# Second sequence's output projection as fp32 products, taps by channel half, new orders of work

## The edit

FULL_ATT goes from 1 to 2, so that the output projection of the first two sequences, not of the first alone, is made of fp32 products of y2 and wo_f; the splits of y2 for the second sequence go. ScalarE's evacuations and last taps of the convolutions are steps of one channel half each, no longer loops over both. The projections signal once per channel half. The order of the steps in each engine's loop is another, the loads' too. In the listing the old order is kept for PE; for SP, ACT, DVE and POOL only the new one is shown, in the lines marked + and the unmarked ones.

```diff
@@ -25,7 +25,7 @@
-FULL_QKV, FULL_TRANSFORM, FULL_ATT, FULL_HID = 2, 1, 1, 1
+FULL_QKV, FULL_TRANSFORM, FULL_ATT, FULL_HID = 2, 1, 2, 1
 def program(nc, uT, u, wqkvT, woT, w1, w2, ssmT, drow, bo_in, b2, cols_in, rw_in, tables_in, out):
...
@@ -304,7 +304,7 @@
                         last = product(out_ap, [(wqkv_hi[:, m, es[k]], wqkv_lo[:, m, es[k]], u_hi[s % 2][:, k, :],
                                                  u_lo[s % 2][:, k, :]) for k in range(KD)],
                                        late=(u_lo_done, s + 1 - FULL_QKV) if e == 0 else None)
-                last.then_inc(qkv_ready[m], 1)
+                    last.then_inc(qkv_ready[m], 1)
...
@@ -477,37 +477,37 @@
             pe.wait_ge(zeroed, 1)
             keep_warm(Y, 9)
             for i in range(-3, 9):
+                at(i - 1, down_lo, 0, 2)
+                at(i, ffn_up_first)
+                at(i - 1, down_lo, 0, 3)
+                at(i + 1, inverse)
                 if i == -2:
                     filters(0)
-                at(i, ffn_up_first)
-                at(i - 1, down_lo, 1, 3)
-                at(i + 1, inverse)
                 at(i, ffn_up, 2)
                 at(i + 2, transpose_kv)
                 at(i, ffn_up, 3)
-                at(i + 1, attention_out)
-                at(i, down_hi, 0, 0)
-                at(i, down_hi, 1, 0)
                 if i == -2:
                     filters(1)
+                at(i + 1, attention_out)
+                at(i + 2, forward)
+                at(i, down_hi, 1, 0)
+                at(i, down_hi, 0, 0)
+                at(i, down_hi, 1, 1)
                 at(i, down_hi, 0, 1)
-                at(i + 2, forward)
+                at(i, down_lo, 1, 0)
+                at(i, down_hi, 1, 2)
+                at(i, down_lo, 1, 1)
+                at(i, down_hi, 1, 3)
                 at(i + 3, project, 0)
+                at(i, down_lo, 1, 2)
+                at(i + 3, project, 2)
                 at(i, down_lo, 0, 0)
-                at(i, down_hi, 1, 1)
+                at(i, down_lo, 1, 3)
                 at(i, down_hi, 0, 2)
+                at(i + 1, transpose_x1)
+                at(i + 3, project, 1)
                 at(i, down_lo, 0, 1)
                 at(i, down_hi, 0, 3)
-                at(i, down_hi, 1, 2)
-                at(i + 3, project, 1)
-                at(i + 1, transpose_x1)
-                at(i, down_lo, 0, 2)
-                at(i, down_lo, 1, 0)
-                at(i, down_lo, 0, 3)
-                at(i, down_lo, 1, 1)
-                at(i + 3, project, 2)
-                at(i, down_hi, 1, 3)
-                at(i, down_lo, 1, 2)
         @block.scalar
         def _(act):
...
@@ -216,29 +216,29 @@
                 sp.wait_ge(out_ready, 2 * s + 2)
                 sp.dma_start(out_rows[s], r2[s % 2][:, :, :]).then_inc(stored[s % 2], 16)
+            for i in range(-5, 10):
+                at(i + 3, load_x)
                 if i == -3:
                     sp.dma_start(tables[:, :], tables_in).then_inc(ld_tab, 16)
                 if i == -2:
+                    sp.dma_start(w2_f[:, :], w2).then_inc(ld_w2, 16)
+                at(i + 4, load_u)
+                if i == -2:
+                    sp.dma_start(bo[:, 0, :], bo_in).then_inc(ld_bo, 16)
                     sp.dma_start(wo_f[:, :], woT).then_inc(ld_wo, 16)
+                at(i, store)
+                if i == -5:
+                    sp.dma_start(cols[:, :], cols_in).then_inc(ld_cols, 16)
+                if i == -2:
+                    sp.dma_start(w1_f[:, :], w1).then_inc(ld_w1, 16)
+                if i == -3:
+                    sp.dma_start(b2_rows[:, :], bass.broadcast_tensor_aps(b2, b2_rows[:, :])[0]).then_inc(ld_b2, 16)
+                if i == -1:
                     sp.dma_start(rw[:, :], rw_in).then_inc(ld_rw, 16)
                 if i == -4:
                     sp.dma_start(wqkv_f[:, 1, :], wqkvT[:, 1, :]).then_inc(ld_wqkv[1], 16)
                     sp.dma_start(skip[:, :], drow).then_inc(ld_ssm, 16)
                     sp.dma_start(ssm[:, :, :], ssmT).then_inc(ld_ssm, 16)
...
-            def evacuate(s, m):
-                act.wait_ge(qkv_ready[2 * m], s + 1)
-                if s == 0:
+            def evacuate(s, m, e):
+                act.wait_ge(qkv_ready[2 * m], 2 * s + 2)
+                if s == 0 and e == 0:
                     act.wait_ge(ld_cols, 16)
                 after(act, conv_step[m], 4 * s)
-                for e in range(KD):
-                    bcol = (C_BK, C_BQ)[m] + e
-                    act.activation(pad[:, m, e, PAD:], (KPS, QPS)[m][:, e, :], ACT.Identity,
-                                   bias=cols[:, bcol:bcol + 1]).then_inc(evacuated[m], 1)
-
-            def last_tap(s, m):
+                bcol = (C_BK, C_BQ)[m] + e
+                act.activation(pad[:, m, e, PAD:], (KPS, QPS)[m][:, e, :], ACT.Identity,
+                               bias=cols[:, bcol:bcol + 1]).then_inc(evacuated[m], 1)
+
+            def last_tap(s, m, e):
                 if m == 0:
                     after(act, kv_ready, 2 * s)
                 else:
                     after(act, y2_ready, s)
-                for e in range(KD):
-                    act.wait_ge(evacuated[m], 2 * s + e + 1)
-                    wcol, bcol = (C_KW, C_QW)[m] + 2 * KD + e, (C_CKB, C_CQB)[m] + e
-                    act.activation(acc[:, m, e, :], pad[:, m, e, PAD:], ACT.Identity, bias=cols[:, bcol:bcol + 1],
-                                   scale=cols[:, wcol:wcol + 1]).then_inc(tapped[m], 1)
+                act.wait_ge(evacuated[m], 2 * s + e + 1)
+                wcol, bcol = (C_KW, C_QW)[m] + 2 * KD + e, (C_CKB, C_CQB)[m] + e
+                act.activation(acc[:, m, e, :], pad[:, m, e, PAD:], ACT.Identity, bias=cols[:, bcol:bcol + 1],
+                               scale=cols[:, wcol:wcol + 1]).then_inc(tapped[m], 1)
...
@@ -645,51 +643,57 @@
             act.dma_start(wqkv_f[:, 2, :], wqkvT[:, 2, :]).then_inc(ld_wqkv[2], 16)
             act.wait_ge(zeroed, 4)
             act.activation(gate_t[:, :], mhalf[:, :], ACT.Gelu_apprx_tanh)
+            for i in range(-1, 10):
+                at(i - 2, split_h, 0)
+                at(i - 1, split_y2)
+                if i == 0:
+                    keep_filter()
+                at(i - 2, gelu, 2)
+                at(i, split_kvT)
+                at(i + 1, split_u)
+                at(i - 2, gelu, 3)
+                at(i - 2, split_h, 2)
+                at(i - 2, split_h, 3)
+                at(i - 2, make_gate)
+                at(i, last_tap, 1, 0)
+                at(i - 3, spread2)
                 if i == 2:
+                    split_w1(3)
+                if i == 0:
+                    split_w2(0)
+                at(i, last_tap, 1, 1)
+                if i == 0:
+                    split_w2(2)
+                at(i + 1, evacuate, 0, 0)
+                at(i - 1, norm1)
+                at(i + 1, last_tap, 0, 0)
+                at(i - 1, split_x1T)
+                if i == 0:
+                    split_wqkv(0)
+                at(i + 1, evacuate, 0, 1)
+                if i == 0:
+                    split_w1(0)
+                at(i - 3, norm2)
+                at(i + 1, last_tap, 0, 1)
+                if i == -1:
+                    split_wqkv(2)
+                    split_wqkv(1)
+                at(i + 1, evacuate, 1, 0)
+                if i == 0:
                     split_w1(2)
                 if i == 1:
+                    split_weight(ld_wo, wo_hi[:, :], wo_f[:, :], wo_hi_done)
+                at(i - 1, gelu, 0)
+                if i == 0:
                     split_w1(1)
                     split_w2(3)
+                at(i - 1, gelu, 1)
+                at(i + 1, evacuate, 1, 1)
+                at(i - 1, split_h, 1)
                 if i == -1:
+                    split_weight(ld_tab, tab_hi[:, :], tables[:, 0:2 * P], tab_hi_done)
+                if i == 1:
+                    split_w2(1)
         @block.vector
         def _(dve):
...
@@ -891,58 +895,60 @@
             for i in range(-2, 10):
                 if i == 9:
+                    tail_stats(1)
+                at(i - 2, residual2, 0)
+                at(i - 1, split_h, 1)
+                at(i + 1, split_kvT)
+                if i == 9:
                     tail_stats(0)
                 if i == -1:
                     set_cols()
                     turn_filter(0)
+                if i == 9:
+                    tail_norm(1)
+                at(i, residual1)
+                if i == -1:
+                    turn_filter(1)
+                if i == 9:
+                    tail_norm(0)
+                at(i - 1, split_h, 3)
                 at(i, stats_1)
                 at(i, aggregate1)
                 at(i + 1, filter_products, 0)
                 at(i + 1, filter_products, 1)
+                at(i, norm1_last)
                 if i == 1:
                     rest_w1(1)
+                at(i + 1, conv, 1)
                 if i == 1:
```

(126 more changed lines are left out.)

## The program it belongs to

```python
q = conv3(u @ Wq.T + bq); k = conv3(u @ Wk.T + bk); v = u @ Wv.T + bv   # conv3: depthwise, causal
kv = k * v
y = irfft(rfft(kv, 2L) * rfft(ssm_kernel, 2L), 2L)[..., :L]
y = (y + kv * D_skip) * q
x = layernorm(u + y @ Wo.T + bo)                                        # x1 in the kernel
h = gelu(x @ w1 + b1)                                                   # capacity keeps all 256 positions
x = layernorm(x + (h @ w2 + b2) * sigmoid(x @ router_weight + router_bias))
```

## The kernel as it stood

| | |
|---|---|
| median of 3 runs | 190.51 us (189.55 to 190.66) |
| profiled execution, own time | 190.38 us |
| its span | 188.6 us |
| granted TensorE clock | 0.998 |
| busy: PE / DVE / ACT / POOL | 180.3 / 154.2 / 121.6 / 61.0 us |
| share of the chain that ended last | PE 88%, DVE 7%, issue 2%, POOL 1% |

### One profiled run, no edit

One profiled execution on the slowest core, in us unless ns is written; L12 is line 12 of the kernel. 1 busy time (PEld: TensorE's weight loads), 2 busy tenths in 40 slices (PEclk: granted clock), 3 DMA queues, 4 the chain that ended last, 5 costly groups with the idle time before them and its releaser, 6 DMA issues.

```text
span 188.6 us, 3964 instructions
## 1 busy us (share of the span) xinstructions
PE 180.3 (96%) x1372; PEld 173.2 (92%) x1372; DVE 154.2 (82%) x349; ACT 121.6 (64%) x277; POOL 61.0 (32%) x88
## 2 busy tenths in 40 slices
PE   7999779999999999999999999999999999999990
PEld 7877669999999999999999999999999999999980
DVE  0289999997999996998979896998879899875254
ACT  3477535796356973688376963687377857664960
POOL 1022057029300481009500581009500470261352
PEclk9999999999999999999999999999999999999999
DMA  6993104001200000500014000300012001001003
GB/s 205 379 411 107 58 1 141 0 5 43 96 3 0 0 0 3 165 3 3 0 41 133 0 0 3 111 2 3 0 55 56 5 0 56 5 0 56 3 0 111
DMA packets 7269, 10.69 MB, mean 57 GB/s; under 512 B 721, under 2 KB 5202, under 8 KB 6994
## 3 DMA queue, kind: packets, MB, share of 16 engines
q1 hardware_dynamic: 6962, 9.92, 15.1%
q10 hardware_dynamic: 288, 0.52, 0.8%
HBM read 8.34 MB, written 2.10 MB: 55 GB/s over the span
## 4 chain that ended last, share of the span: by engine, by line
PE 88%; DVE 7%; issue 2%; POOL 1%; POOLq 0%; ACT 0%; DVEq 0%
PE bank L257 12%; PE bank L462 8%; PE bank L463 8%; PE bank L470 8%; PE bank L361 7%; PE bank L261 6%; PE bank L398 4%; PE spectrum L398 3%; PE spectrum L399 3%; PE spectrum L402 3%; PE bank L399 3%; PE bank L402 3%; PE bank L301 3%; PE spectrum L257 3%; PE bank L267 2%; PE bank L391 2%
## 5 line engine op out<-in xcount | busy, mean ns | idle before, releaser
L973 POOL TENSOR_TENSOR h_lo<-h_f,h_hi 128x512 fp32r<-128x512 f32 x16 | 20.7, 1295 | 87.5 <-ACT h_hi L592 72.4
L463 PE MATMUL bank<-w_lo,h_hi 128*128 128x256 f32 x128 | 31.7, 281 | 0.0
L462 PE MATMUL bank<-w_hi,h_hi 128*128 128x256 f32 x128 | 31.7, 281 | 0.0
L707 DVE SCALAR_TENSOR_TENSOR acc<-pad,cols,acc 128x256 f32<-128x256 f32 x64 | 26.2, 476 | 1.5 <-ACT acc L541 1.5
L462 PEld LDWEIGHTS bank<-w_hi,h_hi 128*128 128x128 f32 x128 | 24.1, 188 | 0.0
L463 PEld LDWEIGHTS bank<-w_lo,h_hi 128*128 128x128 f32 x128 | 24.1, 188 | 0.0
L470 PE MATMUL bank<-w_hi,h_lo 128*128 128x256 f32 x128 | 22.1, 285 | 0.0
L735 DVE TENSOR_TENSOR M<-spectrum,H 128x1024 f32<-128x1024 f32 x16 | 19.4, 1210 | 0.0
L470 PEld LDWEIGHTS bank<-w_hi,h_lo 128*128 128x128 f32 x128 | 17.8, 189 | 0.1
L541 ACT ACTIVATE acc<-pad,cols 128x256 f32<-128x256 f32 x32 | 17.1, 592 | 0.0
L530 ACT ACTIVATE pad<-bank,cols 128x256 f32<-128x256 f32 x32 | 13.3, 467 | 5.8 <-PE bank L301 3.8
(11 more groups left out here) (141 smaller groups left out, 528.0 us busy)
## 6 DMA issues: line engine op xcount, KB each, us to landing
w_f<-w_in SPq DMA_DIRECT2D x2, 1024.0 KB, 8.6
u_fa<-uT_in SPq DMA_DIRECT2D x4, 256.0 KB, 3.6
u_fb<-uT_in SPq DMA_DIRECT2D x4, 256.0 KB, 3.6
x_fa<-u_in SPq DMA_DIRECT2D x4, 256.0 KB, 3.1
x_fb<-u_in SPq DMA_DIRECT2D x4, 256.0 KB, 2.9
out<-r2a SPq DMA_DIRECT2D x4, 256.0 KB, 2.2
out<-r2b SPq DMA_DIRECT2D x3, 256.0 KB, 2.2
wqkv_f<-wqkvT_in ACTq DMA_DIRECT2D x2, 256.0 KB, 3.9
```

The lines of the kernel that those rows point to most:

```text
L462: pe.matmul(FFN[t][:, 0, :], h_hi[:, f, ts], w2_hi[:, fs], start=f == 0, stop=False)
L463: last = pe.matmul(FFN[t][:, 0, :], h_hi[:, f, ts], w2_lo[:, fs], start=False, stop=False)
L707: dve.scalar_tensor_tensor(out=a, in0=pad[:, m, e, tap:tap + L], scalar=cols[:, wcol:wcol + 1], in1=a, op0=ALU.mult, op1=ALU.add).then_inc ...
L973: pool.tensor_tensor(h_lo[:, 2 * g:2 * g + 2, :], h_f[:, POOL_PAIRS.index(g), :, :], h_hi[:, 2 * g:2 * g + 2, :], ALU.subtract).then_inc(h ...
```

## Measured

Change in run time: +1.0%.

The changed kernel takes 192.02 us (median of 4 runs, 191.75 to 192.17) against 190.58 us before in the same call: 1.44 us more, ratio 1.010 with a 95% interval of 1.0072 to 1.0128. The forecast was 190.4 us, no change. The profiled execution's own time is 192.01 us, its span 189.8 us, its granted clock 0.998.

The account below looks back on a forecast made before the run. TensorE was taken to bound the kernel. Own work +0.3, hesitation -0.15, opening +0.15 and tail -0.3 us summed to 0.0, so 190.4 us was predicted, range 188.8 to 191.9.

Parts of the forecast that it names:

- the opening: Stretch up to the transposes of the second sequence's kv: 0.15 us later, the rest of v's delay hiding behind filter products.
- idle stretch: TensorE's 2.17 us wait ahead of the second sequence's kv transposes, released by VectorE; claimed to stay.
- fp32 products: Second sequence's output projection: eight fp32 entries (1.96 us) replace twelve split products (1.61 us), adding about 0.3 us.
- vanishing hesitation: At the first split product of the second sequence's output projection: some 0.2 us, of which 0.15 us was counted as saved.
- the end: Last FFN tile's residual, 0.34 us after TensorE's last products: more products between the tiles would save 0.3 us.
- steady stages: TensorE's stretch after the opening, busy digit 9 in nearly every slice: claimed to stay full, adding nothing.
- has the same list of work up to the second kv, in another order: VectorE in the opening: work only reordered, q's taps ahead of the sums, so the 2.17 us idle stretch stays.
- v as the last projection: Projections become k, q, v: v comes at about 11.3, kv product had started at 10.90; 0.15 us later.
- the prediction's own warning of a starved TensorE: Reordered loads and weight splits might starve TensorE once for 2.5 us, giving 193.0 us; slower by over 1%: chance 0.12.

## Afterwards

### Why the prediction was wrong

The prediction was 190.4 us, no change, and said that the opening would end 0.15 us later with its idle stretch unchanged, that fp32 products would cost 0.3 us, of which a vanishing hesitation would give back 0.15, that the end would give back 0.3 us, and that the steady stages would stay full. The kernel took 1.44 us more, 192.02 against 190.58 us. The main cause is that the new order of VectorE's work puts steps that TensorE waits for later in the opening: TensorE's second transposes of kv came 0.5 us later than before, counted from ScalarE's first evacuation of k, in a second trace of the changed kernel, and 1.5 us later in the first, where one VectorE instruction also collided with one of GpSimd. Beside it stand 0.3 us for a last store that waits in the wrong order and 0.5 us in TensorE's stretch between.

- **The opening, wrong, and the largest part.** The step that failed is the sentence that VectorE "has the same list of work up to the second kv, in another order", so that the idle stretch ahead of the second transposes stays. The sum of durations was right, the waits were not. From ScalarE's first evacuation of k to the second sequence's transposes of kv the kernel before took 16.78 us, the changed one 18.31 us in its profiled execution, 1.53 us more where 0.15 was forecast. 1.0 us of it is a collision: one tap (one multiply-add of the short convolution) took 1492 ns, not 478, because GpSimd's subtraction for the low part of w2 (21.73 to 23.16 us) overlapped it. With that subtraction alone made later the tap took 476 ns and the stretch was 17.30 us. The collision varies from one execution to the next: in a second trace of the same changed kernel, in which w1's load landed later, it did not occur, and the stretch was 17.30 us too. What part of the executions has it was not measured. The untraced ones fit it, no more: the changed kernel's spans at a granted clock of 0.995 or more were 189.8 to 190.4 us, those with the subtraction later 188.8 to 190.1, and those of the kernel before in that call 187.6 to 189.6.
- The Trainium skill, GPSIMD Engine Reference, Key points, says that GpSimd shares its SBUF interfaces with VectorE, and names instructions with two SBUF inputs as a case of contention. The traces agree: the tap reads pad and acc, both in SBUF, and waited. In the run with the subtraction later, from 24.20 to 25.47 us, the low part of the tables, again of two SBUF inputs, took 0.72 us where the changed kernel shows 0.41, and the product with a PSUM bank right ahead of it took 0.68 us in both. VectorE with the subtraction later, then the tables' part in the changed kernel:

```profile
24.43 0.68 DVE L762 TENSOR_TENSOR y<-bank,acc 128x512 f32<-128x512 f32 x1
25.03 0.72 DVE L868 TENSOR_TENSOR tab_lo<-tables,tab_hi 128x256 fp32r<-128x256 f32 x1
```

```profile
25.55 0.41 DVE L868 TENSOR_TENSOR tab_lo<-tables,tab_hi 128x256 fp32r<-128x256 f32 x1
```

- **The rest of the opening** is mostly the late skip row, a row of 256 elements that VectorE adds to the filter. TensorE's first filter products wait for it, and they stand ahead of the first transposes: by the timeline these started 4.83 us after the first evacuation of k, not 4.11. With the addition ahead of the taps again, beside the subtraction later and the stores in tile order, it was 4.38 us, and the whole trace was 0.38 us shorter. Put behind the taps in the kernel before, alone, the addition cost 0.41 us. The 0.27 us that remained fit the taps by channel half, though no run put those back: with the addition early, TensorE's transposes wait for kv, and its product started 3.45 us after the first evacuation, not 3.04, as VectorE's taps waited 0.51 us for ScalarE's between the halves. The prediction put 0.15 us there, for v as the last projection. It looked at v and at the filter products, not at what the latter wait for, and v is not what binds: in the changed kernel the projections ended at 10.18 us, and kv's product started at 10.44, behind VectorE's addition. The new order of sums and taps itself gained about 0.2 us (12.48 us from the first to the second transposes in the second trace of the changed kernel, 12.67 before).
- **fp32 products, right in size, the hesitation wrong.** With them alone in the kernel before TensorE's stretch grew by 0.30 us. The 0.15 us that the prediction took off again, for a hesitation of 0.2 us at the first split product, did not come back. There is no such hesitation: the row of that product starts at 42.50, but by the chain of waits the products ahead of it end at 42.85, and the twelve split ones take 1.42 us, to 44.27, against 1.73 us for eight fp32 entries. The prediction compared a row's length (1.96) with a distance between starts (1.61); by starts the first sequence's eight entries take 1.61 us too (25.34 to 26.95). That the difference of 0.3 us came out right is partly luck.
- **The end, right in part, result missed.** The last tile no longer waits for VectorE (0.34 us after TensorE's end before, 0.14 now). But the loop that issues the last two stores still took tile 0 first, and tile 0 is now the last one finished. From TensorE's end to the span's end it went from 5.08 to 5.34 us. With the stores in the order of the tiles it was 4.87 us: 0.2 us gained, where 0.3 was forecast, and 0.5 lost to the store loop.
- **Steady stages, nearly right.** 0.2 us beside the fp32 term. The new order of VectorE brings a wait in the second half, where the low part of x1 stands behind the taps and TensorE waits 0.3 us for it; that this is the whole of the 0.2 us was not tested. The chain of waits of the changed kernel:

```profile
157.52 0.14 DVE acc L711
...
157.91 0.69 DVE x1T_lo L807
...
158.64 0.50 PE bank L402 x2
```

Together, without the collision, the traces give 0.5 us for the opening, 0.5 for TensorE's stretch behind it and 0.3 for the end, 1.3 us, beside 1.44 us of the medians. With the collision it is 2.3 us, in an execution whose loads landed 1.1 us earlier. So an execution with early loads and the collision takes about as long as one with later loads and none (spans of 189.8 and 190.0 us), and the medians do not say how much of the 1.44 us is the collision. Two edits to the changed kernel, the subtraction later and the stores in order, brought 192.02 us down to 190.70 us; each alone gave 191.47 and 191.83 us.

What stays open: three of six executions in the second run of the changed kernel took 194.3 us with a granted clock of 0.987, and three of twelve with four edits (the two, the skip row early, the old loads) took 192.3 to 193.0 us at 0.983 to 0.991; none of them was traced. That TensorE starved once in their opening and its clock fell, as in the kernel before with the new loads, and as the prediction's own warning of a starved TensorE has it, is only argued. Open too is the time outside the span, which is up to 0.5 us longer in some executions of the reordered kernels.

### What to carry to other kernels

When a tuned order is changed, a list of the same work is not the same time: go through each step that moves and ask which other engine waits for it first, small ones above all (the late addition of a row of 256 elements cost 0.4 us here). When the order in which tiles finish is turned round, turn round every loop that waits for them. And a weight preparation on GpSimd is better put beside VectorE work that reads PSUM, as one such product did not change here, than beside work with two SBUF operands on the chain. Where the profile's zero wanders with the first loads, count from the first step that they release.

### What the runs showed of the hardware

- A VectorE instruction of 0.48 us with two SBUF inputs took 1.49 us when it came 0.2 us after the start of a GpSimd subtraction of 128x512, and the GpSimd instruction took 1.43 us, not 1.28. Where such a subtraction started at 23.75 us and a tap at 23.80, in the run with the stores in tile order, the tap took 0.48 us as ever and the subtraction 1.65 us.
- VectorE's tiny operations were longer beside GpSimd's too: the negation of two means took 0.82 us while GpSimd added bo to x, and 0.17 us at its first occurrence, when GpSimd was idle. In the kernel before it took 0.17 us in the three places where GpSimd was idle and 0.25 to 0.73 us in the five where GpSimd was at a 128x512 subtraction. The timeline of DVE in the changed kernel, both places:

```profile
29.58 0.17 DVE L788 TENSOR_SCALAR neg_mean<-mean_var 128x2 f32<-128x2 f32 x1
...
47.36 0.82 DVE L788 TENSOR_SCALAR neg_mean<-mean_var 128x2 f32<-128x2 f32 x1
```

- After an idle stretch of 5.67 us in the kernel before with the new loads (21.60 to 27.27 us), TensorE's granted clock was 1.00 until 25 us, 0.50 (1.2 GHz, the lower of its two levels) from 26 to 32 us, and back at 1.00 from 35 us on. After idle stretches of 1.4 and 1.6 us in the changed kernel's trace it was 1.00 in every window from 15 to 35 us.
